# Transposing later batches by DMA instead of on TensorE in a sandwich layer kernel

## What was changed

For batches 1 to 3 the transposes on TensorE are left out. ScalarE writes the high half as rows, straight from its normalisation; VectorE normalises the float32 tile in place and subtracts the high half from it, to the low half as rows; SyncE then turns both halves, 128 x 1024 float16 each, by a DMA transpose from SBUF to SBUF. The readers wait for these DMAs. GpSimd computes one more small column per tile of x. The absolute sums of the experts' input come from the normalised float32 tile. The slots of the front, QK, V, maxima, scores, heads, and experts' input move by some places. Batch 0 keeps its way, and a batch still has 192 slots.

```diff
 BARE = bare_plan()
-BESIDE = beside_plan(front=(2, 5, 8, 11, 18, 21, 24, 27), lags=(2, 4, 4, 5), qk=(17, 18, 33, 34),
-                     v={19: (0, 1), 20: (2, 3), 35: (4, 5), 36: (6, 7)}, maxima=40, scores=64,
-                     heads=(103, 110, 117, 124, 147, 151, 155, 159), hlags=(2, 3, 5, 6),
-                     hidden=(143, 147, 151, 155, 159, 163, 167, 171), glags=(2, 3, 6), sums=178, onward=182)
+BESIDE = beside_plan(front=(0, 3, 6, 9, 17, 20, 23, 26), lags=(3, 4, 5), qk=(18, 19, 35, 36),
+                     v={20: (0, 1), 21: (2, 3), 37: (4, 5), 38: (6, 7)}, maxima=42, scores=66,
+                     heads=(108, 114, 120, 126, 148, 152, 156, 160), hlags=(2, 3, 5, 6),
+                     hidden=(142, 146, 150, 154, 158, 162, 166, 170), glags=(1, 2, 3, 7), sums=178, onward=182)
...
+    xrow = [at("xrow0_hi", [P, D], F16, r1 + 40 * kb), at("xrow0_lo", [P, D], F16, r1 + 46 * kb)]
+    xrow_odd = at("xrow1", [P, 2, D], F16, 149 * kb - 512)
+    hrow = at("hrow", [P, 2, 2, D], F16, r1 + 24 * kb)
+    habs = at("habs", [P, D], F16, r1 + 40 * kb)
...
         def load_x(b, t):
             if t >= 3:
-                sp.wait_ge(front_tp, b * TT + t - 2)
+                sp.wait_ge(front_lo, b * TT + t - 2)
             else:
-                sp.wait_ge(tail_norm, b * TT)
+                sp.wait_ge(tail_norm if b == 1 else tail_lo, b * TT)
+                sp.wait_ge(abs_done, b * TT)
                 sp.wait_ge(x1_stored[t], b * 32)
             sp.dma_start(xa[:, t % 3, :], x_v[b, t]).then_inc(xa_landed[t % 3], 16)
+
+        def turn_x(b, t):
+            sp.wait_ge(front_lo, b * TT + t + 1)
+            if t == 0:
+                sp.wait_ge(gate_done, b)
+                sp.wait_ge(x1_stored[3], b * 32)
+            if t == 4:
+                sp.wait_ge(v_mm, b * TT + 4)
+            for a in range(2):
+                sp.dma_start_transpose(xt[a][:, :, t % 4 * P:(t % 4 + 1) * P], x_row(t, a)).then_inc(x_turned[t], 16)
+
+        def turn_h(b, t):
+            sp.wait_ge(tail_lo, b * TT + t + 1)
+            if t == 0:
+                sp.wait_ge(l1_mm, 2 * b * HALF_JOB)
+            for a in range(2):
+                sp.dma_start_transpose(ht[a][:, :, t * P:(t + 1) * P], hrow[:, t % 2, a, :]).then_inc(h_turned[t], 16)
...
             if t < 4:
                 sp.wait_ge(v_mm, (b + 1) * TT)
             else:
-                sp.wait_ge(tail_norm, b * TT + t - 3)
+                sp.wait_ge(tail_lo if b else tail_norm, b * TT + t - 3)
+                if b:
+                    sp.wait_ge(abs_done, b * TT + t - 3)
                 sp.wait_ge(x1_stored[t % 4], b * 32 + 16)
...
-                if b and s.turn.get(k, TT) + 3 < TT:
-                    load_x(b, s.turn[k] + 3)
+                if b and k in s.turn:
+                    turn_x(b, s.turn[k])
+                    if s.turn[k] + 3 < TT:
+                        load_x(b, s.turn[k] + 3)
...
+                if b and k in s.hturn:
+                    turn_h(b, s.hturn[k])
...
-            if kind != "x" or b == 0:
-                pool.wait_ge(rstd_ready[kind], n)
-                nc.gpsimd.tensor_scalar(shift[kind][:, t:t + 1], mv[kind][:, t, 0:1], rstd[kind][:, t:t + 1], -1.0,
-                                        ALU.mult, ALU.mult).then_inc(shift_ready[kind], 1)
...
-        def front_tile(b, t):
-            pe.wait_ge(front_norm, b * TT + t + 1)
+        def front_tile(t):
+            pe.wait_ge(front_norm, t + 1)
             if t >= 2:
-                pe.wait_ge(front_lo, b * TT + t - 1)
-            elif b:
-                pe.wait_ge(gate_done, b)
+                pe.wait_ge(front_lo, t - 1)
             bank = PAIR[t % 2]
             dst = ps[:, bank:bank + 2, :].rearrange("p a (c q) -> p (a c) q", q=P)
             for c in range(DC):
-                last = pe.transpose(dst[:, c, :], x_tile(b, t)[:, c * P:(c + 1) * P], ident[:])
+                last = pe.transpose(dst[:, c, :], xa0[:, t, c * P:(c + 1) * P], ident[:])
             last.then_inc(front_tp, 1)
...
-                if n % 2 == 0:
-                    pe.wait_ge(front_lo, b * TT + 4 * half + 4)
+                if n % 2 == 0 and b:
+                    for t in range(4 * half, 4 * half + 4):
+                        pe.wait_ge(x_turned[t], b * 32)
+                elif n % 2 == 0:
+                    pe.wait_ge(front_lo, 4 * half + 4)
...
         def gate_tile(b, t):
-            pe.wait_ge(tail_lo, b * TT + t + 1)
+            if b:
+                pe.wait_ge(h_turned[t], b * 32)
+            else:
+                pe.wait_ge(tail_lo, t + 1)
...
                 if layer == 0 and n == 0 and job % 2 == 0:
-                    pe.wait_ge(tail_lo, (job // 2 + 1) * TT)
+                    if job:
+                        for t in range(TT):
+                            pe.wait_ge(h_turned[t], job // 2 * 32)
+                    else:
+                        pe.wait_ge(tail_lo, TT)
...
+        def row_high(b, t):
+            if t == 0:
+                act.wait_ge(gate_done, b)
+            if t >= 2:
+                act.wait_ge(x_turned[t - 2], b * 32)
+            normalise("x", b, t, x_row(t, 0), xa[:, t % 3, :]).then_inc(front_hi, 1)
...
+        def hrow_high(b, t):
             if t == 0:
                 act.wait_ge(x1_done, b * TT + 1)
-                if b:
-                    act.wait_ge(pv_done, (b + 1) * STEPS)
-                else:
-                    act.wait_ge(w_saved, 32)
+                act.wait_ge(pv_done, (b + 1) * STEPS)
             elif t >= 2:
-                act.wait_ge(abs_done, b * TT + t - 1)
-            normalise("x1", b, t, xn[:, t % 2, :], xres[:, t % 4, :]).then_inc(tail_norm, 1)
-
-        def tail_high(b, t):
-            act.wait_ge(tail_tp, b * TT + t + 1)
-            if t == 0 and b:
-                act.wait_ge(l1_mm, 2 * b * HALF_JOB)
-            bank = turn_bank(b, t)
-            src = ps[:, bank:bank + 2, :].rearrange("p a (c q) -> p (a c) q", q=P)
-            nc.scalar.activation(ht[0][:, :, t * P:(t + 1) * P], src, ACT.Copy).then_inc(tail_hi, 1)
-
-        def tail_abs(b, t):
-            act.wait_ge(tail_tp, b * TT + t + 1)
-            nc.scalar.activation(xn[:, t % 2, :], xn[:, t % 2, :], ACT.Abs, accum_out=asum[:, abs_col(t):abs_col(t) + 1]
-                                 ).then_inc(abs_done, 1)
+                act.wait_ge(h_turned[t - 2], b * 32)
+            normalise("x1", b, t, hrow[:, t % 2, 0, :], xres[:, t % 4, :]).then_inc(tail_hi, 1)
+
+        def hrow_abs(b, t):
+            act.wait_ge(tail_norm, b * TT + t + 1)
+            if t == 0:
+                act.wait_ge(ot_done, (b + 1) * UNITS)
+            else:
+                act.wait_ge(abs_done, b * TT + t)
+            nc.scalar.activation(habs[:], xres[:, t % 4, :], ACT.Abs, accum_out=asum[:, abs_col(t):abs_col(t) + 1]).then_inc(abs_done, 1)
...
         def front_normal(b, t):
-            dve.wait_ge(rstd_ready["x"], b * TT + t + 1)
+            dve.wait_ge(front_hi, b * TT + t + 1)
             nc.vector.tensor_scalar(xa[:, t % 3, :], xa[:, t % 3, :], mv["x"][:, t, 0:1], rstd["x"][:, t:t + 1],
                                     ALU.subtract, ALU.mult).then_inc(front_norm, 1)
 
-        def front_low(b, t):
-            dve.wait_ge(front_hi, b * TT + t + 1)
-            low(x_half(b, t // 4), t % 4, PAIR[t % 2]).then_inc(front_lo, 1)
...
+        def row_low(b, t):
+            dve.wait_ge(front_norm, b * TT + t + 1)
+            if t >= 2:
+                dve.wait_ge(x_turned[t - 2], b * 32)
+            nc.vector.tensor_tensor(x_row(t, 1), xa[:, t % 3, :], x_row(t, 0), ALU.subtract).then_inc(front_lo, 1)
...
+        def hrow_normal(b, t):
             dve.wait_ge(tail_hi, b * TT + t + 1)
-            low(ht, t, turn_bank(b, t)).then_inc(tail_lo, 1)
+            dve.wait_ge(x1_stored[t % 4], b * 32 + (t // 4 + 1) * 16)
+            nc.vector.tensor_scalar(xres[:, t % 4, :], xres[:, t % 4, :], mv["x1"][:, t, 0:1], rstd["x1"][:, t:t + 1],
+                                    ALU.subtract, ALU.mult).then_inc(tail_norm, 1)
+
+        def hrow_low(b, t):
+            dve.wait_ge(tail_norm, b * TT + t + 1)
+            if t >= 2:
+                dve.wait_ge(h_turned[t - 2], b * 32)
+            nc.vector.tensor_tensor(hrow[:, t % 2, 1, :], xres[:, t % 4, :], hrow[:, t % 2, 0, :], ALU.subtract
+                                    ).then_inc(tail_lo, 1)
```

More of the change, by code:

```diff
@@ L146, in beside_plan @@
     return Plan(
-        stats=table(front), norm=moved(front, lags[0]), turn=moved(front, lags[1]), high=moved(front, lags[2]),
-        low=moved(front, lags[3]), qk={k: ((n, 0, NPROD),) for n, k in enumerate(qk)}, qk_evac=moved(qk, 1),
+        stats=table(front), high=moved(front, lags[0]), norm=moved(front, lags[0]), low=moved(front, lags[1]),
+        turn=moved(front, lags[2]), qk={k: ((n, 0, NPROD),) for n, k in enumerate(qk)}, qk_evac=moved(qk, 1),
         v={k: tuple((u, 0, NPROD) for u in us) for k, us in v.items()}, v_evac=v,
```

(124 more changed lines are left out.)

## The computation

```python
x = x + layernorm(attention(layernorm(x)))   # 8 heads of 16, qk and v projections of 128 columns each
x = x + layernorm(experts(layernorm(x)))     # gate picks 2 of 3 experts per batch

def experts(h):                               # shapes and the routing, shortened
    ratio = mean(abs(h[:, 307:])) / (mean(abs(h[:, :307])) + 1e-8)     # per batch
    scores = softmax(concat([h, ratio]) @ gate_w + gate_b)
    top_val, top_idx = top_k(scores, 2); top_val /= top_val.sum(-1) + 1e-8
    # expert j of both ranks is taken from the batch's first row: top_idx[:, 0, i]
    out_j = act_j(h @ w1[j] + b1[j]) @ w2[j] + b2[j]                   # tanh, gelu, silu
    return sum(top_val[..., i] * out_(top_idx[:, 0, i]) for i in (0, 1))
```

## Where the time went without the edit

| | |
|---|---|
| median of 3 runs | 2030.59 us (2027.43 to 2037.96) |
| the profiled execution | 2028.75 us, span 2027.0 us |
| TensorE busy | 1931.8 us, 95% |
| VectorE, ScalarE, GpSimd busy | 947.7, 731.4, 493.9 us |
| queue 1, share of 16 DMA engines | 36.2% |
| chain that ended last, by engine | PE 81%, DVE 7%, POOL 5%, DMA 2% |
| stretch 726 to 1205 us (one batch): PE, DVE, ACT busy | 475.70, 232.34, 181.19 of 479 us |
| x blocks, L811, and experts' input blocks, L987, in that stretch | 64 transposes each |

### One profiled run, no edit

One profiled execution on the slowest core, in us unless ns is written; L12 is line 12 of the kernel. 1 busy time (PEld: TensorE's weight loads), 2 busy tenths in 40 slices (PEclk: granted clock), 3 DMA queues, 4 the chain that ended last, 5 costly groups with the idle time before them and its releaser, 6 DMA issues.

```text
span 2027.0 us, 27085 instructions
## 1 busy us (share of the span) xinstructions
PE 1931.8 (95%) x10944; PEld 842.5 (42%) x10944; DVE 947.7 (47%) x1446; ACT 731.4 (36%) x892; POOL 493.9 (24%) x582
## 2 busy tenths in 40 slices
PE   6788599999999999999999999999999999999998
PEld 4212355333335545433334545533333554444443
DVE  6785554665433554465523644375533452121122
ACT  4167422134554432224454432214454432311211
POOL 7679578000021420000021530000012241000013
PEclk9799599999999999999999999999999999999999
DMA  6776477421213553212122464212212244212323
GB/s 230 247 252 213 183 270 249 146 87 69 96 56 136 176 215 110 89 53 74 63 104 94 147 236 152 99 43 84 84 74 103 106 167 156 83 52 81 137 85 124
DMA packets 95272, 264.88 MB, mean 131 GB/s; under 512 B 11296, under 2 KB 49440, under 8 KB 86560
## 3 DMA queue, kind: packets, MB, share of 16 engines
q1 hardware_dynamic: 95136, 263.06, 36.2%
HBM read 181.10 MB, written 81.92 MB: 130 GB/s over the span
## 4 chain that ended last, share of the span: by engine, by line
PE 81%; DVE 7%; POOL 5%; DMA 2%; issue 2%; ACT 1%; SPq 1%; POOLq 0%; DVEq 0%; ACTq 0%
PE ps L1046 32%; PE ps L1057 28%; PE ps L930 6%; PE ps L832 3%; PE ps L916 3%; PE ps L880 3%; PE ps L848 1%; POOL xres L738 1%; PE ps L972 1%; PE ps L811 1%; DVE mpart L1351 1%; PE ps L987 1%; POOL wso L755 1%; DVE mpart L1347 1%; DVE zt L1493 1%
## 5 line engine op out<-in xcount | busy, mean ns | idle before, releaser
L1046 PE MATMUL ps<-ht,wring 128*128 128x512 f16 x3072 | 695.0, 380 | 5.3 <-DMA wring<-scr_w 5.3
L1057 PE MATMUL ps<-wring,hid 128*128 128x512 f16 x3072 | 695.4, 379 | 0.0
L1046 PEld LDWEIGHTS ps<-ht,wring 128*128 128x128 f16 x3072 | 293.4, 98 | 380.8 <-issue 54.5
L1057 PEld LDWEIGHTS ps<-wring,hid 128*128 128x128 f16 x3072 | 286.8, 98 | 387.6 <-issue 68.3
L1154 ACT ACTIVATE p<-ps 128x1024 f32<-128x1024 f32 x256 | 259.0, 1024 | 330.4 <-PE ps L916 329.7
L1347 DVE TENSOR_REDUCE mpart<-ps 128x2 f32<-128x1024 f32 x218 | 265.9, 1225 | 194.6 <-PE ps L880 193.7
L1486 DVE TENSOR_TENSOR hid<-act,hid 128x512 f16<-128x512 f32 x128 | 99.5, 778 | 342.7 <-ACT hid L1206 342.4
L1205 ACT ACTIVATE act<-ps,b 128x512 f32<-128x512 f32 x128 | 87.7, 685 | 347.3 <-PE ps L1046 347.3
L725 POOL TENSOR_TENSOR vare_y<-mv_y,eps 128x1 f32<-128x1 f32 x32 | 6.1, 189 | 706.5 <-DVE mv_y L1301 706.5
L1505 DVE SCALAR_TENSOR_TENSOR zt<-ps,tvs,zt 128x512 f32<-128x512 f32 x128 | 95.4, 745 | 171.3 <-PE ps L1057 171.3
L930 PE MATMUL ps<-p,v 128*32 128x512 f32 x1024 | 139.0, 615 | 0.5 <-ACT p L1154 0.4
(11 more groups left out here) (137 smaller groups left out, 1601.8 us busy)
## 6 DMA issues: line engine op xcount, KB each, us to landing
wring<-scr_w SPq DMA_DIRECT2D x63, 1024.0 KB, 5.4
scr_w<-wso SPq DMA_DIRECT2D x36, 512.0 KB, 7.4
xa<-in_x SPq DMA_DIRECT2D x32, 512.0 KB, 4.3
xres<-in_x SPq DMA_DIRECT2D x32, 512.0 KB, 4.2
scr_x<-xres SPq DMA_DIRECT2D x32, 512.0 KB, 2.6
scr_z<-zt SPq DMA_DIRECT2D x32, 512.0 KB, 2.9
zt<-scr_z SPq DMA_DIRECT2D x32, 512.0 KB, 4.1
x1b<-scr_x SPq DMA_DIRECT2D x32, 512.0 KB, 3.8
```

The source lines that it names most:

```text
L1046: last = pe.matmul(dst, wring[:, slot, c, w, f % 2 * P:(f % 2 + 1) * P], ht[a][:, c, half * BANK:(half + 1) * BANK], start=third == 0 and ...
L1057: last = pe.matmul(dst, hid[a][:, c, t * P:(t + 1) * P], wring[:, 2 * dh:2 * dh + 2, c, w, :], start=c == 0 and i == 0, stop=c == DC - 1 a ...
```

## Forecast, written ahead of the run

TensorE was taken to bound the kernel where the change acts: 2030.6 - 41.8 for transposes leaving + 7 for row waits + 6 for queue waits = about 2002 us. It predicted 2000 us, 8 in 10 between 1984 and 2032.

## Measured

The kernel now needs 1.0% more time.

The changed kernel took 2053.01 us (median of 4 runs, 2046.40 to 2062.74) beside 2031.12 us before: a ratio of 1.0105, interval 1.0072 to 1.0138. It is 22 us slower, where 31 us less were forecast.

A forecast was written before the change was run, and what follows sets the result against it.

The forecast's parts named there:

- the full gain of 41.8 us: Three batches, eight tiles, two uses: 48 groups of eight fp32 transposes leave TensorE's chain at 0.87 us each, 41.8 us.
- TensorE bounds the stages: In the steady batches TensorE works nearly all the time, so what leaves its stream shortens the span almost one for one.
- a pair of DMA transposes costs about 3.5 us: On the queue: estimated by size from a 512 KB load of x landing in 3.3 us, if transposes move like copies.
- fits in four slots: Between turn and reader: four slots of some 1.8 to 2.3 us, 7 to 9 us, hold a 3.5 us pair.
- 1 us of waiting at each half of QK: Around 724 to 764 us wqkv, x and expert weights share the queue; 1 us before each half, 6 us in all.
- a transpose has to be several times slower than a copy to lose, 10 us for a pair: Strongest way to slower: six QK halves lose 17 us each, 102 us, ending near 2,090 us; chance of slower 0.18.
- the extra steps on ScalarE, VectorE and GpSimd cost 7 us of waits: One more VectorE normalisation per tile of experts' input, 0.81 us: waits of about 0.3 us at some 24 tiles, 7 us.

## Review

### Why the prediction was wrong

The forecast was 2000 us, with 1984 to 2032 as its range; the kernel took 2053 us, 22 more than before. The main cause is that the DMA transposes land too late for their readers, behind other traffic on SyncE's one queue and with too little time before the gates: they cost 44 us, where 6 had been allowed. The other 20 us that are missing from the full gain of 41.8 us lie in the longer way of the rows through ScalarE, VectorE and GpSimd, where 7 had been allowed.

Below, a stage runs from the first expert matmul of a batch to that of the next: the first stage has the experts of batch 0 beside the attention of batch 1, and each stage has 192 slots of the schedule.

**That TensorE bounds the stages, and that 48 transpose groups of 0.87 us leave it: right.** In both later stages eight slots with three groups fell from 16.43 to 13.81 us, 3 x 0.87. But of the 41.8 us none was left at the end.

**That a pair of DMA transposes costs about 3.5 us, fits in four slots, and needs 1 us of waiting at each half of QK, 6 us in all: this step failed, and it is the main cause.** With all DMA transposes left out, and their readers waiting for the rows themselves, the kernel took 2008.7 us instead of 2053.0: they cost 44 us. The time of one of them was not the mistake: it lands in 3.4 us. A pair takes longer than the 3.5 us of the estimate, 4.4 us at the shortest and 5.1 as the median of the second stage's sixteen pairs, but that still fits in the 7 to 9 us that the plan left. The mistake was the allowance for what shares the queue. The prediction named the loads of wqkv, x and expert weights there and gave them 1 us at each half of QK, and nothing at the gates. In the second stage a 1 MB weight load went out 0.6 us ahead of the last pair before QK; that pair took 6.9 us to issue and 9.0 us until both had landed, and QK started 4.4 us late. Issuing this one load behind the transposes took the kernel to 2042.5 us and slots 16 to 24 of the second stage from 36.6 to 29.7 us. Giving the gates two slots more on top took it to 2033.5, with both later stages 7 us shorter than before the change. So in the later stages the transfers are affordable, and their order and deadlines were what cost. The price of the transposes, allowed at 6 us, was 7 us at QK and 4 to 5 at the gates in each later stage, and 22 in the first. No kernel that still did all its work came out faster than the one before: 2033.5 us stood beside 2029.1.

**What the wait cost beyond its length was left out.** After the idle time before QK the granted clock averaged 0.67 over 7.9 us, part of it at 1.2 GHz instead of 2.4, and the first QK block took 7.84 us, the second, of the same 24 matmuls, 5.18: 2.7 us on top of the 4.4 us of waiting.

**That a transpose has to be several times slower than a copy to lose, 10 us for a pair: the side was named, the mechanism was another.** With plain copies of the same pieces to the same places, the third stage still took 474.9 us, against 479.8 with transposes and 468.15 with neither: more than half of the cost is that of any pass through the queue. The Trainium skill (Advanced Engine Details and Errata, X-Bar Transpose (TRN2)) calls such transposes as fast as regular DMAs, at 350 to 400 GB/s. By the time to landing the runs agree, 3.4 us against 3.6 for a copy. By the time on the DMA engines they do not: the queue's share of the 16 DMA engines rose from 36.2% of 2027 us to 44.0% of 2052 for 96 transposes, by estimate 1.76 us or about 149 GB/s each, and to 41.5% of 2053 with copies, 1.23 us each. Issuing one took SyncE 1.3 us against 0.6.

**That the extra steps on ScalarE, VectorE and GpSimd cost 7 us of waits, 2.3 in each stage: near in the later stages, wrong in the first.** Without DMA transposes each later stage gained 10.3 of its 13.9 us, so 3.6 us were lost in each. The first stage gained nothing, 483.2 against 483.3 us, so 13.8 were lost. There ScalarE cannot write a row before GpSimd has computed its shift, GpSimd is splitting weights for 4 to 5.6 us at a time, and the experts' activations stand behind that wait on ScalarE: in the kernel after TensorE waited 9.9 us for them between 262 and 366 us. ScalarE's waits there:

```profile
ACT xrow L1139 <- POOL shift_x L761: 22.9, 4, 9.0
...
ACT xrow_hi L1139 <- DMA xt<-xrow_lo: 8.3, 1, 8.3
```

The prediction treated all three stages as one. In the first, GpSimd's splits and their traffic both delay the rows: with the splits' arithmetic cut the stage stayed at 505.2 us, with their traffic cut to a quarter it fell to 495.1, with both to 482.4. How much GpSimd costs there when there are no DMA transposes was not run by itself, so for these 13.8 us the cause is argued from the waits and not shown.

### What to carry to other kernels

When work moves from a bound engine to a DMA, price it where it lands: what stands ahead of it in that queue at that moment, and how many us lie between the last input and the first reader, stage by stage. The usual time to landing says little; here 3.4 us, the median, became 8.1 behind a 1 MB load. Issue small transfers with a near reader ahead of large ones with a far reader before asking for a faster mechanism. The Trainium skill (DMA: Bandwidth & Descriptors, Rules for kernel authors) says to issue early and wait late; giving the gates two slots more, worth 9.0 us of 2042.5, agrees. Both moves together were worth 19.5 us.

When an experiment that removes one of two suspects changes nothing, remove both before clearing either: the cut in GpSimd's work was worth 0 us alone, and 13 us once the traffic was gone.

### What the runs showed of the hardware that was not expected

A DMA can hold the engine that issues it: a transpose that took 1.24 us to issue at the shortest took 5.36 us behind a 1 MB load, and SyncE issued nothing in that time. With the load moved behind it the pair took 2.72 us to issue instead of 6.90.

Some of VectorE's operations whose operands all lie in SBUF take longer while GpSimd is busy. The kernel after, 245 to 365 us, with GpSimd busy for 100 us (busy, mean ns):

```profile
L1557 DVE TENSOR_TENSOR hid<-act,hid 128x512 f16<-128x512 f32 x12 | 15.7, 1304 | 15.3 <-ACT hid L1252 15.3
L1371 DVE TENSOR_SCALAR xa<-xa,mv_x,rstd_x 128x1024 f32<-128x1024 f32 x8 | 9.1, 1131 | 24.5 <-ACT xrow L1139 12.7 <-ACT xrow_hi L1139 11.8
L1382 DVE TENSOR_TENSOR xrow<-xa,xrow 128x1024 f16<-128x1024 f32 x4 | 8.0, 2002 | 0.0
...
L1351 DVE BATCH_NORM_STATS2 stats_x<-xa 128x6 f32<-128x512 f32 x7 | 4.8, 680 | 0.6 <-DMA xa<-in_x 0.6
```

The same stretch with GpSimd's splits cut, GpSimd busy for 30 us:

```profile
L1559 DVE TENSOR_TENSOR hid<-act,hid 128x512 f16<-128x512 f32 x12 | 8.3, 691 | 20.5 <-ACT hid L1254 20.5
L1373 DVE TENSOR_SCALAR xa<-xa,mv_x,rstd_x 128x1024 f32<-128x1024 f32 x8 | 6.5, 812 | 15.5 <-ACT xrow_hi L1141 8.1 <-ACT xrow L1141 7.4
L1384 DVE TENSOR_TENSOR xrow<-xa,xrow 128x1024 f16<-128x1024 f32 x4 | 4.8, 1211 | 0.0
...
L1353 DVE BATCH_NORM_STATS2 stats_x<-xa 128x6 f32<-128x512 f32 x7 | 4.8, 685 | 1.0 <-DMA xa<-in_x 1.0
```

1304 against 691 ns, 1131 against 812, 2002 against 1211; the statistics, which read SBUF too, did not change, 680 against 685. The subtraction is one of those that slow down since it reads SBUF only. In the kernel before, where it read PSUM, it kept its time in the same stretch, with GpSimd busy for 90 us (1218 ns, against 1225 in the stretch from 724 to 764 us):

```profile
L1307 DVE TENSOR_TENSOR xt<-ps,xt 128x1024 f16<-128x1024 f32 x8 | 9.7, 1218 | 8.7 <-ACT xt L1120 8.7
```

The Trainium skill (SBUF — State Buffer, SBUF: two separate sides) names a port pair that VectorE and GpSimd share as an exclusive lock. The two stretches agree that some operations of VectorE are held up beside GpSimd; whether by a lock no run here shows.
